# Alternating array halves, earlier masks and later weight loads in a fused token, attention and expert kernel

### What does this kernel compute?

```python
h = tok(x, ...)                       # 3 x (layernorm, conv2d, relu), layernorm, @ out_w
h = concatenate([h, txt], axis=1)     # 128 batches, 205 tokens, 64 features
h = h + attn(layernorm(h), ...)       # q, k, v and gates; scan over the tokens:
#   M = f_s * M + i_s * v k^T;  n = f_s * n + i_s * k
#   h = sigmoid(o) * (M q) / max(|n q|, 1e-6);  then an RMS norm
h = h + ffn(layernorm(h), ...)        # gate, top 2 of 16, softmax, relu(x w1 + b1) w2 + b2
```

### What does the change do?

- TensorE: the sums, the scores and the token products go through the two halves of partitions or columns in alternation, where before all products of one half came before those of the other.
- VectorE: masks 0 and 1 come ahead of the statistics of the third norm; the offsets are read, and masks 2 and 3 made, ahead of its shift. In turns of the tail a chunk's last part comes after the residual.
- ScalarE: the root of the third norm comes after the experts' step at place 10.
- Plan: no places with two steps in turn 16; the slots whose steps lie at place 2 of turn 17 or later take all 12 weight buffers, and their weights are issued at most 6 places ahead of the step.

```diff
@@ plan
-                for _ in range(2 if NG <= t < NG + 3 and here % PLACES in (6, 8, 9) else 1):
+                for _ in range(2 if NG < t < NG + 3 and here % PLACES in (6, 8, 9) else 1):
...
-    late_slot = next((s.slot0 for s in segs if s.routed >= LATE), NQ)
+    late_slot = next((q for q in range(NQ) if step_place[step_of[q]] >= LATE * PLACES + 2), NQ)
...
-            weight = after(None, routed * PLACES + (0 if routed > NG else 6) + q - seg_of_slot[q].slot0)
+            weight = after(None, max(LATE * PLACES, routed * PLACES, step_place[step_of[q]] - 6))
@@ VectorE
-                if (t, 0) in FINISH:
+                if (t, 0) in FINISH and on(t):
                     close_last(FINISH[t, 0])
                 if on(t - 3):
                     residual(t - 3)
+                if (t, 0) in FINISH and not on(t):
+                    close_last(FINISH[t, 0])
...
+                if on(t - 2):
+                    for n in range(2):
+                        mask(t - 2, n)
                 if on(t - 1):
                     norm_stats(3, t - 1, relu_done[3], 2 * t)
                 bias_results(t, 9)
                 if on(t - 2):
-                    for n in range(2):
-                        mask(t - 2, n)
-                if on(t - 1):
-                    norm_shift(3, t - 1)
-                if on(t - 2):
                     normalizer(t - 2)
                 bias_results(t, 10)
+                for s in routed_at(t, True):
+                    take_offsets(s)
                 if on(t - 2):
                     mask(t - 2, 2)
                     mask(t - 2, 3)
+                if on(t - 1):
+                    norm_shift(3, t - 1)
+                if on(t - 2):
                     weigh(t - 2)
-                for s in routed_at(t, True):
-                    take_offsets(s)
@@ ScalarE
-                if on(t - 1):
-                    root(3, t - 1)
                 if on(t + 1):
                     high(0, t + 1, conv_done[1], t * 3 + 3)
                 evict(t, 10)
+                if on(t - 1):
+                    root(3, t - 1)
@@ TensorE, tokens
-                for q in range(2):
-                    for n, (wt, half) in enumerate(((w_hi, 0), (w_hi, 1), (w_lo, 0))):
+                for n, (wt, half) in enumerate(((w_hi, 0), (w_hi, 1), (w_lo, 0))):
+                    for q in range(2):
@@ TensorE, scores
-                for h in range(2):
-                    q = slice(64 * h, 64 * h + 64)
-                    k_, q_ = A["kT"][q, n, :], A["qT"][q, n, :]
-                    pe.matmul(tile[:, h, 0:S], k_[:, 0:128], q_, start=True, stop=True)
-                    mm = pe.matmul(tile[0:T2, h, S:S + T2], k_[:, 128:S], q_[:, 128:S], start=True, stop=True)
+                rows_ = [slice(64 * h, 64 * h + 64) for h in range(2)]
+                for h, q in enumerate(rows_):
+                    pe.matmul(tile[:, h, 0:S], A["kT"][q, n, 0:128], A["qT"][q, n, :], start=True, stop=True)
+                for h, q in enumerate(rows_):
+                    mm = pe.matmul(tile[0:T2, h, S:S + T2], A["kT"][q, n, 128:S], A["qT"][q, n, 128:S], start=True, stop=True)
@@ TensorE, sums
-                    p = 2 * n + c_
-                    for h in range(2):
-                        o = slice(64 * h, 64 * h + 64)
-                        b = 2 * p + h
-                        v0, v1, v2 = (vt[r, p, 128 * s_ + 64 * h:128 * s_ + 64 * h + 64]
-                                      for r, s_ in ((slice(0, 64), 0), (slice(64, 128), 0), (slice(0, T2), 1)))
-                        at_ = 218 * c_
-                        pe.matmul(tile[o, 1, at_ + 141:at_ + 218], v2, st[0:T2, b, S:S + T2], start=True, stop=True)
-                        pe.matmul(tile[o, 0, S * c_:S * c_ + S], v0, st[0:64, b, 0:S], start=True, stop=True)
-                        mm = pe.matmul(tile[o, 1, at_:at_ + 141], v1, st[64:128, b, 64:S], start=True, stop=True)
+                    p, at_ = 2 * n + c_, 218 * c_
+                    for r, s_, dst, from_ in ((slice(0, T2), 1, tile[:, 1, at_ + 141:at_ + 218], S),
+                                              (slice(0, 64), 0, tile[:, 0, S * c_:S * c_ + S], 0),
+                                              (slice(64, 128), 0, tile[:, 1, at_:at_ + 141], 64)):
+                        for h in range(2):
+                            o = slice(64 * h, 64 * h + 64)
+                            mm = pe.matmul(dst[o], vt[r, p, 128 * s_ + 64 * h:128 * s_ + 64 * h + 64],
+                                           st[r, 2 * p + h, from_:S + T2 if s_ else S], start=True, stop=True)
```

More of the change, by code:

```diff
@@ L1054, in _ @@
                 if on(t - 2):
-                    for n in range(2):
-                        mask(t - 2, n)
+                    normalizer(t - 2)
+                bias_results(t, 10)
+                for s in routed_at(t, True):
+                    take_offsets(s)
+                if on(t - 2):
+                    mask(t - 2, 2)
+                    mask(t - 2, 3)
                 if on(t - 1):
@@ L1059, in _ @@
                 if on(t - 2):
-                    normalizer(t - 2)
-                bias_results(t, 10)
-                if on(t - 2):
-                    mask(t - 2, 2)
-                    mask(t - 2, 3)
                     weigh(t - 2)
-                for s in routed_at(t, True):
-                    take_offsets(s)
                 if on(t - 1):
```

### What did one profiled run look like?

One profiled execution on the slowest core, in us unless ns is written; L12 is line 12 of the kernel. 1 busy time (PEld: TensorE's weight loads), 2 busy tenths in 40 slices (PEclk: granted clock), 3 DMA queues, 4 the chain that ended last, 5 costly groups with the idle time before them and its releaser, 6 DMA issues.

```text
span 2121.1 us, 33160 instructions
## 1 busy us (share of the span) xinstructions
PE 1767.6 (83%) x9872; PEld 1037.5 (49%) x9872; DVE 1388.5 (65%) x3080; ACT 1223.4 (58%) x2741; POOL 1121.9 (53%) x1036
## 2 busy tenths in 40 slices
PE   4689889799999999999999999999998867675440
PEld 1234444355555555555555555555555544555430
DVE  3344676757687878787878787878776583554124
ACT  2346575658485958586767675767665635443220
POOL 3111210706475757575757575757574757174755
PEclk9899899899999999999999999999997866675555
DMA  4000010224454545353545444545444537555532
GB/s 165 16 18 19 1 46 1 82 77 133 114 142 111 147 107 153 102 158 101 157 106 155 110 136 124 139 118 140 118 133 118 145 98 197 145 156 138 151 100 48
DMA packets 308435, 234.59 MB, mean 111 GB/s; under 512 B 98272, under 2 KB 290656, under 8 KB 308128
## 3 DMA queue, kind: packets, MB, share of 16 engines
q1 hardware_dynamic: 262120, 193.70, 32.5%
q0 software_dynamic: 26624, 26.93, 5.4%
q10 hardware_dynamic: 19512, 11.84, 2.1%
HBM read 169.67 MB, written 62.66 MB: 110 GB/s over the span
## 4 chain that ended last, share of the span: by engine, by line
POOL 43%; issue 36%; PE 9%; DVE 6%; ACT 2%; DMA 2%; SPq 1%; ACTq 0%; POOLq 0%; DVEq 0%
POOL xs_dram L1446 20%; POOL got L1463 13%; POOL act L1393 6%; PE conv_bank L1507 3%; PE double L1618 2%; POOL res L1393 2%; PE double L1607 1%; PE double L1531 1%; POOL st L1463 1%; ACT x_room L1103 1%; PE double L1612 1%; DVE stats L748 1%; DMA x_tile<-xs_dram 1%; DVE full L765 1%; DMA xs_dram<-rows,slot 0%
## 5 line engine op out<-in xcount | busy, mean ns | idle before, releaser
L1507 PE MATMUL conv_bank<-act,w_hi 128*128 128x512 f16 x2400 | 744.0, 392 | 80.4 <-POOL act L1393 63.7
L1446 POOL DMA_INDIRECT xs_dram<-rows,slot x416 | 483.4, 1162 | 192.8 <-issue 125.1
L1463 POOL DMA_INDIRECT got<-es_dram,slot x390 | 403.8, 1035 | 133.7 <-issue 116.3
L1393 POOL TENSOR_TENSOR act<-full,act 128x512 f16<-128x512 f32 x128 | 156.9, 1252 | 591.7 <-ACT act L1110 591.4
L1507 PE MATMUL conv_bank<-act,w_lo 128*128 128x512 f16 x1200 | 469.0, 391 | 0.0
L1507 PEld LDWEIGHTS conv_bank<-act,w_hi 128*128 128x128 f16 x2400 | 235.5, 100 | 382.6 <-issue 95.9
L1507 PEld LDWEIGHTS conv_bank<-act,w_lo 128*128 128x128 f16 x1200 | 119.4, 100 | 154.3 <-issue 15.8
L953 DVE TENSOR_TENSOR o_tile<-o_tile,expert 128x256 f32<-128x256 f32 x152 | 71.3, 469 | 184.5 <-ACT o_tile L1257 184.5
L1248 ACT ACTIVATE xT<-double 128x256 f32<-128x256 f32 x176 | 66.1, 375 | 207.5 <-PE double L1618 181.2
L1252 ACT ACTIVATE hid<-double,expert 128x128 f32<-128x128 f32 x608 | 172.5, 372 | 2.0 <-issue 2.0
L1618 PE MATMUL double<-expert,hid 128*128 128x64 f32 x1216 | 167.0, 284 | 2.9 <-ACT hid L1252 2.9
(11 more groups left out here) (264 smaller groups left out, 3385.5 us busy)
## 6 DMA issues: line engine op xcount, KB each, us to landing
expert<-in_experts SPq DMA_DIRECT2D x590, 128.5 KB
x_tile<-xs_dram SPq DMA_DIRECT2D x176, 128.0 KB
es_dram<-o_tile SPq DMA_DIRECT2D x176, 128.0 KB
x_room<-in_x SPq DMA_DIRECT2D x16, 768.0 KB, 4.6
stream<-tok_dram SPq DMA_DIRECT2D x16, 768.0 KB
tok_dram<-tm SPq DMA_DIRECT2D x13, 576.0 KB
xs_dram<-rows,slot POOLq DMA_INDIRECT x416
got<-es_dram,slot POOLq DMA_INDIRECT x390
```

The source lines that it names most:

```text
L1393: last = pool.tensor_tensor(halves(k, 1)[:, w], full_of(k)[:, w], halves(k, 0)[:, w], ALU.subtract)
L1446: pool.indirect_dma_start(xs_dram[s.no % XR], bass.IndirectOffsetOnAxis(ap=slot[0:p, s.no % GR, m, col:col + 1], axis=0), rows[0:p, rows_a ...
L1463: pool.indirect_dma_start(got[BUFFER[c]][0:p, col - first, m, :], None, es_dram[s.no % ER][0:s.slots * QR], bass.IndirectOffsetOnAxis(ap=s ...
L1507: mm = pe.matmul(dst, wt[k][:, o:o + T], src[:, half, w_in, :, kh:kh + J], start=(n == 0), stop=(n == last_n))
```

### What were the times without the change?

| what | before |
|---|---|
| time, median of 3 runs | 2129.35 us (2127.34 to 2129.88) |
| the profiled execution: its time, its span | 2122.89 us, 2121.1 us |
| busy: TensorE, VectorE, ScalarE, GpSimd | 83%, 65%, 58%, 53% |
| TensorE busy and granted clock, 600 to 1573 us | 932.35 of 973 us, 0.97 |
| granted clock, 1065 to 1069 us (scores) | 0.50 |
| granted clock, 1682 to 1798, 1798 to 1915, 1915 to 2031 us | 0.71, 0.72, 0.52 |
| sums of one turn on TensorE | 1087.31 to 1090.37 and 1091.38 to 1094.44 us |
| TensorE's waits for expert weights from 1682 us on | 9.9 us in 2 waits |

### What happened to the run time?

Run time went up by 1.5%.

The changed kernel takes 2159.89 us (median of 4 runs, 2158.7 to 2163.35) where the kernel before took 2128.35 us in the same comparison: a ratio of 1.0154, 95% interval 1.0135 to 1.0172. It is slower. Its profiled execution has a span of 2158.5 us against 2121.1 us.

The account below looks back on a forecast made before the run. Two nearly balanced limits: TensorE's own work and the loop through VectorE, ScalarE and GpSimd. Turns 0 to 5 us less plus tail 5 us less summed to 5 to 10 us less: 2121 us, between 2075 and 2155.

Parts of the forecast that it names:

- which loop sets the turn: Turns of 109 us: the loop from TensorE's first convolution over VectorE, ScalarE and GpSimd back; TensorE's own work nearly balances it.
- the wait would move: TensorE reaches the next first convolution 5 us sooner, waits there for GpSimd instead, and may start it at the low clock.
- the mask's wait: TensorE's wait of 2.5 us a turn, late in its turn; with the halved clock behind it, an estimated 5 us a turn.
- 2.5 us into the loop for the low clock: First convolution: TensorE may start it at the low clock after the new wait, putting some 2.5 us into the loop.
- Its strongest way to the other side: Wait before the first convolution keeps the clock low longer; loop grows 3 us in each of ten turns; 2155 us.
- net per turn about 0: Per turn about 0, perhaps 0.5 us less; over ten such turns 0 to 5 us less.
- 1.5 to 2.5 us that the sums would give back: Alternating halves inside the loop: of the sums' 2 x 3.06 us a turn, 1.5 to 2.5 us expected back.
- Wrong in sign: the tail: Tail: weights issued nearer to their steps, with all buffers, remove part of TensorE's wait for expert weights; 5 us less.
- The dropped double steps: The dropped double steps of one turn were expected to cost little.
- TensorE's wait for weights: Tail: TensorE waits 9.9 us for expert weights, of which the new plan can remove part.

### Why was the prediction wrong?

**The outcome and its main cause.** The kernel became slower by 1.5% (2159.9 against 2128.4 us), and the new order of VectorE and ScalarE did it: alone it made the kernel before slower by 1.65% (2158.9 us, interval 1.44 to 1.87%). It removed TensorE's wait of 2.5 us at the third scores tile, which cost nothing, because TensorE was not what a turn waited for. A turn is closed by a loop that starts with the first convolution's first column (its first group of products) and comes back to it over VectorE, ScalarE and GpSimd's 26 scatters; TensorE now got to its start 7.0 us ahead of GpSimd instead of 0.7, and waited there. Behind this wait the granted clock was 0.65 in the 6.6 us in which it had been 1.00, and the first column of the convolution took 8.9 us instead of 6.7. An idle time and a low clock that had lain outside the loop now lay inside it. With discarded products that filled the wait and held the clock, the kernel with the new order alone went from 2158.9 to 2126.9 us, within 0.3% of the kernel before, and its turns from 112.6 to 110.15 us, of the 109.0 before. So the low clock is shown to make 2.4 of the 3.6 us; the rest lies in the scatters (below). The time came back by more than the turns account for, because the last turn was also 5.7 us shorter; why is open. Which of the moved pieces of VectorE and ScalarE brings the wait was not tried apart.

The Trainium skill, page "TensorE: Matmul & The Clock Gate", section "HAM oscillation — how this bites in real kernels", tells of a kernel whose TensorE waits in each pass of its loop and so starts each pass at the low clock; the trace agrees, with 1.04 instead of 0.60 us for a pair of products behind each 7.0 us wait.

**Right: which loop sets the turn, and that the wait would move.** The prediction read from the chain of waits that GpSimd's residual closes a turn of 109.0 us, that the mask's wait lies outside, and that TensorE would wait for GpSimd instead. It took TensorE to get there 5 us sooner; the wait grew by 6.3. It put 2.5 us into the loop for the low clock; with the new order alone it was 2.4 (the first column took 9.1 us instead of 6.7). Its strongest way to the other side, a loop 3 us longer in each of ten turns and 2155 us, is what happened: 4.3 us on average over nine turns, and 2159.9. The low clock of 0.50 from 1065 to 1069 us, put down to the scores in the table of the kernel before, covered mostly the convolution column behind them (8.3 us instead of 6.7 in that turn), outside the loop as well.

**Wrong: the step "net per turn about 0".** It set against the clock 1.5 to 2.5 us that the sums would give back inside the loop. The sums gave more, 3.0 us a turn (6.1 to 3.1), but the loop got nothing of it: the expert step behind them needs ScalarE's copy of a turned tile, so TensorE waited 1.65 us there, and behind this wait the clock fell. From the end of the first column to the start of the second it took 11.6 us on average, before and after, and the second column then took 11.0 us on average instead of 10.0. So the short sums made the loop longer: 113.3 us a turn in the changed kernel, 112.6 with the new order alone. With the halves alone the turns averaged 109.8 us against 109.0; only the two of nine turns in which the clock held got shorter, to 107.9. The kernel still gained 0.4% (2114.5 against 2124.0 us), in the last turn and the tail. That a piece of work lies between the start and the end of a loop does not put it on the loop's longest path.

**Missed: the scatters.** With the new order GpSimd's stretch with the 26 scatters grew from 42.7 to 43.9 us in each turn, and stayed there when the clock was held. The prediction had no term for it. GpSimd's and VectorE's timelines show where, first in the changed kernel and then in the kernel before:

```profile
1077.77 2.46 POOL L1449 DMA_INDIRECT xs_dram<-rows,slot  x1 [0.30 <-issue]
```

```profile
1077.60 1.87 DVE L822 TENSOR_TENSOR_SCAN arena<-arena 128x820 f32<-128x820 f32 x1
```

```profile
1066.26 1.44 POOL L1446 DMA_INDIRECT xs_dram<-rows,slot  x1 [0.30 <-issue]
```

```profile
1065.07 1.87 DVE L822 TENSOR_TENSOR_SCAN arena<-arena 128x820 f32<-128x820 f32 x1
```

A scatter that starts just behind the start of VectorE's scan now takes 2.46 us; in the kernel before the scan began 1.2 us ahead of a scatter of 1.44 us, and half of the scatters take about 0.96. That is 1.0 of the 1.2 us. That the scan is what holds the scatter is read from the times alone: in both kernels the scatter ends 0.76 us behind the scan's end. The Trainium skill, page "SBUF — State Buffer", section "Who interferes with whom", says that a VectorE instruction with two inputs in SBUF contends with GpSimd instructions that read SBUF; the trace agrees in this pair, if the scatter, which takes its offsets from a tile in SBUF, counts as one of these.

**Wrong in sign: the tail.** The prediction took 5 us less. The plan alone made the kernel 0.7% slower (2138.4 against 2124.0 us): the last turn 8.7 us shorter, the end from there 19.2 us later. The dropped double steps, named as a small cost, were a gain (alone 2114.4 against 2123.2 us). The waits point to the late weights, issued nearer to their steps: they stand in line for buffers that are not yet free, in queues that have other work behind them. SyncE's queue waited 30.3 us for free buffers where it had waited 3.7, and ScalarE, which issues half of these loads among its own work, stood still for up to 13.3 us. The moved last part of a chunk, in the same run, was not tried apart, so this cause is not shown. The prediction looked only at TensorE's wait for weights (9.9 us, gone with the plan alone) and not at who issues them. In the changed kernel the last turn is 16.4 us shorter and the end from there 19.6 us later, so that its loss of 37.4 us in the profile is about the 34.2 us that it has lost up to there.

### What carries over to other kernels?

Find the loop that sets a turn before a wait is removed: a wait of the busiest engine outside this loop is free, and removing it only moves it to where the loop starts, with the engine's low clock behind it. When engines are that close to balance, ask of each gain where the engine will wait next, and whether that wait stands ahead of the loop's work. A load that is issued late, from an engine that also computes, can make that engine wait for its buffer.

### What did the runs show of the hardware that was not expected?

- A short wait can bring the low clock and need not: behind a wait of 1.65 us at the expert step the granted clock fell in all nine turns of the changed kernel with discarded products in the earlier wait (0.68 in one of them), and with the halves alone in seven of nine (0.77 in one), while in two it stayed at 1.00. Why is not settled.
- Products whose results are thrown away held the clock at full speed: with 28 of them in each 7.0 us wait of the kernel with the new order alone the granted clock from 600 to 1400 us was 1.00, where that kernel had 0.96 without them and the kernel before 0.97.
- A small addition of VectorE took 5.71 us instead of 0.42, from 1202.14 us, while GpSimd made two residuals back to back (1202.17 to 1207.57). That GpSimd held it is read from the times alone. VectorE's timeline of the changed kernel:

```profile
1202.14 5.71 DVE L953 TENSOR_TENSOR o_tile<-o_tile,expert 128x256 f32<-128x256 f32 x1 [1.02 <-ACT o_tile L1260]
```

- Products of 64 or 77 rows by 64 columns in alternating halves of the columns ran twice as fast (1.56 instead of 3.06 us for one half of a turn's sums). The scores, which alternate halves of the rows, stayed at 0.62 us for the group of four.
